# Layer 0 scan: splitting B and C with ScalarE casts and TensorE subtractions

## The diff under test

- The step size: the sigmoid is 0.5 + 0.5 tanh. The factor 0.5 and the offset are folded into the decay's scale and bias, the clamp's bounds and (as a factor 0.5) the weights of B; one VectorE pass over dt goes, and dtu becomes (dt + 1) * u.
- B and C: the copy of the product to bf16 goes to ScalarE; the subtraction of the rounded part is a TensorE product with a negative identity, added on in `pO`; this is done twice, for the middle and the low part. The B/C product is issued before the one for dt.
- The skip D * u: a float32 TensorE product of u with diag(D) begins each half's sum in `pY`, in place of two VectorE passes.

On VectorE:

```diff
                     elif step == 6:
                         eng.wait_ge(dt_tanh_ready, S.nth(i, n))
-                        chain.link(eng.tensor_scalar(dt[n][:, :, :], dt[n][:, :, :], 0.5, 0.5, ALU.mult, ALU.add))
-                        chain.link(eng.tensor_scalar(dt[n][:, :, :], dt[n][:, :, :], 1e-4, 1.0, ALU.max, ALU.min))
-                        eng.tensor_tensor(dtu[n][:, :, :], dt[n][:, :, :], u_in[n][:, :, :], ALU.mult)
-                        eng.wait_ge(bc_in_psum, S.nth(i, n))
-                        chain.link(eng.tensor_copy(bc[n][:, :], pO[:, 0, :]))
-                        chain.link(eng.tensor_tensor(bc_rest[64:128, :], pO[64:128, 0, :], bc[n][64:128, :], ALU.subtract))
-                        chain.link(eng.tensor_copy(bc[n][64:128, :], bc_rest[64:128, :]))
-                        chain.link(eng.tensor_tensor(bc_rest[96:128, :], bc_rest[96:128, :], bc[n][96:128, :], ALU.subtract))
-                        chain.link(eng.tensor_copy(bc[n][96:128, :], bc_rest[96:128, :]))
-                        eng.sem_inc(lane_ready, 1)
+                        chain.link(eng.tensor_scalar(dt[n][:, :, :], dt[n][:, :, :], 2e-4 - 1.0, 1.0, ALU.max, ALU.min))
+                        eng.sem_inc(dt_ready, 1)
+                        eng.scalar_tensor_tensor(out=dtu[n][:, :, :], in0=dt[n][:, :, :], scalar=1.0, in1=u_in[n][:, :, :],
+                                                 op0=ALU.add, op1=ALU.mult)
...
                     eng.wait_ge(y_in_psum, S.nth(i, n))
-                    for h in range(HALVES):
-                        ins = eng.scalar_tensor_tensor(out=y[n][:, h, :], in0=u_in[n][:, h, :], scalar=skip[:, h:h + 1],
-                                                       in1=pY[:, h, :], op0=ALU.mult, op1=ALU.add)
-                    chain.link(ins)
-                    eng.scalar_tensor_tensor(out=y[n][:, :, :], in0=y[n][:, :, :], scalar=0.5, in1=z_gate[n][:, :, :],
+                    eng.scalar_tensor_tensor(out=y[n][:, :, :], in0=pY[:, :, :], scalar=0.5, in1=z_gate[n][:, :, :],
                                              op0=ALU.mult, op1=ALU.mult).then_inc(y_ready, 1)
```

On TensorE:

```diff
+                def less_hi(i, n):
+                    eng.wait_ge(hi_ready, S.nth(i, n))
+                    eng.matmul(pO[:, 0, :], minus_hi[:, :], bc[n][:, :], start=False, stop=True, skip_group_check=True)\
+                       .then_inc(mid_in_psum, 1)
+
+                def less_mid(i, n):
+                    eng.wait_ge(mid_ready, S.nth(i, n))
+                    eng.matmul(pO[:, 0, :], minus_mid[:, :], bc[n][:, :], start=False, stop=True, skip_group_check=True)\
+                       .then_inc(lo_in_psum, 1)
...
                 def sum_states(i, w):
                     n, half, first = unit(w)
+                    if first == 0:
+                        eng.matmul(pY[:, half, :], skip_diag[:, half, :], u_in[n][:, half, :], start=True, stop=False)
                     eng.wait_ge(prod_ready, at(i, w))
...
+                        if w % U == 5:
+                            split(less_hi, i, w, last)
                         if w:
                             sum_states(i, w - 1)
                         elif before is not None:
                             sum_states(before, W_LAST)
+                        if w % U == 6:
+                            split(less_mid, i, w, last)
                         next_b(i, w, last)
```

On ScalarE (step 5 is the tanh of dt):

```diff
                     elif step == 5:
+                        eng.wait_ge(bc_in_psum, S.nth(i, n))
+                        eng.copy(bc[n][:, :], pO[:, 0, :]).then_inc(hi_ready, 1)
                         eng.wait_ge(dt_in_psum, S.nth(i, n))
...
+                def mid(i, n):
+                    eng.wait_ge(mid_in_psum, S.nth(i, n))
+                    eng.copy(bc[n][64:P, :], pO[64:P, 0, :]).then_inc(mid_ready, 1)
+
+                def lo(i, n):
+                    eng.wait_ge(lo_in_psum, S.nth(i, n))
+                    eng.copy(bc[n][96:P, :], pO[96:P, 0, :]).then_inc(bc_ready, 1)
...
                     ins.then_inc(dta_ready, 1)
+                    if between is not None:
+                        between()
                     eng.wait_ge(drive_ready, at(i, w))
...
                     for w in range(LANES * U):
+                        owner = (i, 1) if w < U else (i + 1, 0)
+                        rest = w < U or not last
+                        if rest and w % U == 6:
+                            lo(*owner)
                         if w + 1 < LANES * U:
-                            start_unit(i, w + 1)
+                            start_unit(i, w + 1, (lambda: mid(*owner)) if rest and w % U == 5 else None)
```

More of the change, by code:

```diff
@@ L259, in mamba_stage @@
         bc = [S.sb(f"bc{n}", [P, SEQ], BF16) for n in range(LANES)]
-        bc_rest = S.sb("bc_rest", [P, SEQ])
+        minus_hi = S.sb("minus_hi", [P, P], BF16)
+        minus_mid = S.sb("minus_mid", [P, P], BF16)
+        skip_diag = S.sb("skip_diag", [P, HALVES, P])
+        a_half = S.sb("a_half", [P, HALVES, STATES])
+        a_floor = S.sb("a_floor", [P, HALVES, STATES])
         y = [S.sb(f"y{n}", [P, HALVES, SEQ]) for n in range(LANES)]
@@ L274, in mamba_stage @@
         (weights_in, a_ready, const_ready, xc_in_psum, xc_ready, z_in_psum, z_tanh_ready, z_gate_ready,
-         u_in_psum, u_ready, dt_in_psum, dt_tanh_ready, bc_in_psum, lane_ready, dta_ready, decay_ready,
+         u_in_psum, u_ready, dt_in_psum, dt_tanh_ready, bc_in_psum, hi_ready, mid_in_psum, mid_ready, lo_in_psum,
+         bc_ready, dt_ready, dta_ready, decay_ready,
          b_in_psum, drive_ready, drive_done, c_in_psum, prod_ready, y_in_psum, y_ready, out_in_psum) = (
@@ L278, in mamba_stage @@
                  "weights_in", "a_ready", "const_ready", "xc_in_psum", "xc_ready", "z_in_psum", "z_tanh_ready",
-                 "z_gate_ready", "u_in_psum", "u_ready", "dt_in_psum", "dt_tanh_ready", "bc_in_psum", "lane_ready",
+                 "z_gate_ready", "u_in_psum", "u_ready", "dt_in_psum", "dt_tanh_ready", "bc_in_psum", "hi_ready",
+                 "mid_in_psum", "mid_ready", "lo_in_psum", "bc_ready", "dt_ready",
                  "dta_ready", "decay_ready", "b_in_psum", "drive_ready", "drive_done", "c_in_psum", "prod_ready",
@@ L328, in _ @@
                 eng.tensor_scalar(dt_b[:, :], dt_b[:, :], 0.5, None, ALU.mult)
-                eng.tensor_scalar(a_neg[:, :, :], a_neg[:, :, :], -1.0, None, ALU.mult).then_inc(const_ready, 1)
+                for first in (0, 64, 96):
+                    eng.tensor_scalar(w_bc[:, :, first:first + STATES], w_bc[:, :, first:first + STATES], 0.5, None, ALU.mult)
+                for h in range(HALVES):
+                    eng.tensor_scalar(skip_diag[:, h, :], core.ident[:, :], skip[:, h:h + 1], None, ALU.mult)
+                eng.memset(minus_hi[:, 0:64], 0.0)
+                eng.tensor_scalar(minus_hi[:, 64:P], core.ident[:, 64:P], -1.0, None, ALU.mult)
+                eng.memset(minus_mid[:, 0:96], 0.0)
+                eng.tensor_scalar(minus_mid[:, 96:P], core.ident[:, 96:P], -1.0, None, ALU.mult)
+                eng.tensor_scalar(a_half[:, :, :], a_neg[:, :, :], -0.5, None, ALU.mult)
+                eng.tensor_scalar(a_floor[:, :, :], a_neg[:, :, :], -0.5, 5.0, ALU.mult, ALU.add).then_inc(const_ready, 1)
                 eng.wait_ge(const_ready, 1)
@@ L465, in prepare @@
                         eng.wait_ge(z_gate_ready, S.nth(i, n))
+                        for c in range(HALVES):
+                            ins = eng.matmul(pO[:, 0, :], w_bc[:, c, :], u_in[n][:, c, :], start=(c == 0), stop=(c == HALVES - 1))
+                        ins.then_inc(bc_in_psum, 1)
                         for h in range(HALVES):
@@ L470, in prepare @@
                         ins.then_inc(dt_in_psum, 1)
-                        for c in range(HALVES):
-                            ins = eng.matmul(pO[:, 0, :], w_bc[:, c, :], u_in[n][:, c, :], start=(c == 0), stop=(c == HALVES - 1))
-                        ins.then_inc(bc_in_psum, 1)
+                def less_hi(i, n):
[6 more added lines that the diff above has]
+                       .then_inc(lo_in_psum, 1)
                 def spread_b(i, w):
@@ L477, in spread_b @@
                     if w % U == 0:
-                        eng.wait_ge(lane_ready, S.nth(i, n))
+                        eng.wait_ge(bc_ready, S.nth(i, n))
                     for g in range(GROUP):
@@ L493, in sum_states @@
                         s = first + g
-                        ins = eng.matmul(pY[:, half, :], core.ident[:, :], prod[w % 2][:, g, :], start=(s == 0),
+                        ins = eng.matmul(pY[:, half, :], core.ident[:, :], prod[w % 2][:, g, :], start=False,
                                          stop=(s == STATES - 1))
@@ L505, in project_out, with split @@
                     ins.then_inc(out_in_psum, 1)
+                def split(part, i, w, last):
+                    if w < U:
+                        part(i, 1)
+                    elif not last:
```

(18 more changed lines are left out.)

## The program it belongs to

```python
u = conv(xc) + conv_b
dt = clip(sigmoid(u @ dt_w.T + dt_b), 1e-4, 1.0)
A = -exp(A_log);  Bm = u @ B_w.T;  Cm = u @ C_w.T
# over the steps t, for every channel and state:
dA = exp(clip(dt * A, -5, 5))
state = dA * state + dt * B * u + 1e-6
y = sum(state * C, over states) + D * u
out = (y * silu(z)) @ out_w.T
```

## Baseline

| what | value |
|---|---|
| time, median of three runs | 9178.86 us (9171.59 to 9181.33) |
| the profiled execution's own time | 9176.2 us |
| its span | 9174.6 us |
| first and last scan instruction start at | 56.3 and 1571.4 us |
| 600 to 1400 us: VectorE busy | 754.41 of 800 us |
| 600 to 1400 us: TensorE busy | 637.80 us, granted clock 0.89 |
| 600 to 1400 us: ScalarE busy | 598.39 us |
| scan, mean of one (VectorE, L395) | 2282 ns |
| product with C and drive, means (VectorE, L400, L359) | 1221 and 1218 ns |
| addition and exponential of a unit, means (ScalarE, L579, L581) | 1142 and 1137 ns |

### One profiled run, no edit

How to read it: one execution, slowest core, us unless ns; L and a number is a source line. 1 busy time by engine, 2 the same in 40 slices (tenths; PEclk the granted TensorE clock), 3 DMA queues, 4 the chain that set the end, 5 groups by cost and what they waited for, 6 DMA issues and landing times. The chain is left out here.

```text
span 9174.6 us, 154706 instructions
## 1 busy us (share of the span) xinstructions
PE 7958.6 (87%) x54586; PEld 5654.9 (62%) x54586; DVE 6597.6 (72%) x13012; ACT 5608.4 (61%) x9939; POOL 1519.0 (17%) x1289
## 2 busy tenths in 40 slices
PE   6778786999898888888879999588888888889998
PEld 5666665677675444444557776466665666657666
DVE  7999998677565999999942333777765666567776
ACT  6777776777544888888834443255553555427775
POOL 0000000000121001001001111244431334310002
PEclk9888988999999999999989999799999999989999
DMA  1000000000000122222220000000000000000000
GB/s 32 0 0 0 0 0 3 1 0 0 10 0 17 72 80 75 75 75 80 85 71 0 0 0 2 7 1 0 0 4 7 0 0 0 4 8 1 0 0 21
DMA packets 54628, 167.32 MB, mean 18 GB/s; under 512 B 8074, under 2 KB 31200, under 8 KB 37728
## 3 DMA queue, kind: packets, MB, share of 16 engines
q1 hardware_dynamic: 54496, 165.56, 5.0%
HBM read 157.13 MB, written 8.42 MB: 18 GB/s over the span
## 5 line engine op out<-in xcount | busy, mean ns | idle before, releaser
L1973 ACT ACTIVATE l1a_bond<-l1a_bond,l1a_pos 128x512 f32<-128x512 f32 x1024 | 656.0, 719 | 140.3 <-DVE l1a_bond L1704 139.3
L857 ACT ACTIVATE l1f_hT<-l1f_pH,l1f_b 128x512 f32<-128x512 f32 x512 | 351.9, 687 | 503.8 <-PE l1f_pH L776 495.5
L395 DVE TENSOR_TENSOR_SCAN l0a_state<-l0a_decay,l0a_drive 128x1024 f32<-128x1024 f32 x256 | 584.1, 2282 | 34.0 <-ACT l0a_decay L581 34.0
L1704 DVE TENSOR_TENSOR l1a_bond<-l1a_a_bond,l1a_b_bond_in 128x2048 f32<-128x2048 f32 x256 | 584.8, 2284 | 22.6 <-DVE l1a_prod L1665 12.5
L2480 POOL TENSOR_TENSOR l2t_inv<-l2t_n,minus_half 128x16 f32<-128x16 f32 x128 | 419.9, 3281 | 1041.5 <-DVE l2t_n L2385 1041.3
L711 DVE SCALAR_TENSOR_TENSOR l1f_r<-l1f_pY,l1f_gates,l1f_r 128x128 f32<-128x128 f32 x512 | 144.1, 344 | 623.0 <-PE l1f_pY L784 623.0
L1708 DVE TENSOR_TENSOR l1a_dmg<-l1a_a_dmg,l1a_b_dmg 128x2048 f32<-128x2048 f32 x256 | 584.8, 2284 | 0.0
L1792 PEld LDWEIGHTS l1a_p<-l1a_prod,ident 128*128 128x128 f32 x4096 | 471.5, 193 | 166.5 <-DVE l1a_prod L1665 131.8
L494 PE MATMUL l0a_pY<-l0a_prod,ident 128*128 128x256 f32 x2048 | 564.4, 425 | 1.1 <-DVE l0a_prod L400 1.1
L1792 PE MATMUL l1a_p<-l1a_prod,ident 128*128 128x128 f32 x4096 | 489.3, 278 | 76.0 <-DVE l1a_prod L1665 71.6
L575 ACT ACTIVATE l0a_dta<-l0a_dt,l0a_floor,l0a_a_neg 128x255 f32<-128x255 f32 x1024 | 528.4, 591 | 3.6 <-DVEq L352 3.6
(11 more groups left out here) (475 smaller groups left out, 19525.8 us busy)
## 6 DMA issues: line engine op xcount, KB each, us to landing
l1a_window<-val_rows SPq DMA_DIRECT2D x128, 1024.0 KB, 4.6
val_rows<-l1a_val SPq DMA_DIRECT2D x32, 128.0 KB, 1.9
out<-rows SPq DMA_DIRECT2D x1, 4096.0 KB, 15.9
l1f_w<-L_ffn_W SPq DMA_DIRECT2D x1, 2048.0 KB
l2t_wqkv<-L_ffn_wqkv SPq DMA_DIRECT2D x2, 768.0 KB, 4.5
l0a_w_conv<-L_attn_conv_w SPq DMA_DIRECT2D x1, 1024.0 KB, 5.0
l0a_pick<-bc_pick SPq DMA_DIRECT2D x1, 1024.0 KB, 6.9
l0f_w<-L_ffn_w SPq DMA_DIRECT2D x1, 1024.0 KB, 6.9
```

The lines of the kernel that those rows point to most:

```text
L395: chain.link(eng.tensor_tensor_scan(out=state[k][:, :, :].rearrange("p g s -> p (g s)"), data0=decay[k][:, :, :].rearrange("p g s -> p (g ...
L1704: eng.tensor_tensor(bond[b % RING][:, :, :, :], windows_of(a_bond, b), b_bond_in[:, half, :, :].unsqueeze(1).to_broadcast([P, BATCH, SEQS, ...
L1973: ins = eng.activation(bond[b % RING][:, j, :, :], bond[b % RING][:, j, :, :], ACT.Gelu, bias=pos[:, k:k + 1])
```

## A guess before measuring

VectorE was taken to limit layer 0's scan alone in two stretches, the sixth unit and the sequence's end. 2.6 + 0.95 - 0.5 - 0.7 = 2.35 us, times 32 is 75 us: 9104 us, range 9068 to 9142.

## On the chip

Change in run time: -0.79%.

The kernel went from 9178.5 us to 9103.9 us, the medians of four runs each. The ratio is 0.9921, with a 95% interval of 0.9904 to 0.9939. The change makes it faster by about 75 us.

What follows compares the result with a forecast made beforehand.

Steps and rivals of the forecast that it cites:

- the skip: At the sequence's end: two VectorE passes leave the path, 0.95 us with link; 0.5 us returns as TensorE products.
- The sixth unit: In layer 0's scan: the dt pass and five B/C instructions leave VectorE, 2.6 us a sequence off the path.
- the pass over dt: In the sixth unit: the affine VectorE pass on dt goes, 0.42 us off the path.
- The late copy: In the sixth unit: ScalarE's last copy waits for TensorE's sums, so the decay comes late; 0.7 us a sequence lost.
- The way it could have ended slower: ScalarE/TensorE exchanges fall where TensorE runs slowly: 5.2 us a sequence lost against 2.35 gained, about 9270 us; chance 0.04.
- The clock as a rival cause: In TensorE's gaps: gain comes from its clock; idle products alone save 20 us or more; no chance given.

## Afterwards

### Why the prediction was right in sum, and wrong in the skip

**The main cause.** Splitting B and C on ScalarE and TensorE takes five instructions off VectorE, at a point where VectorE alone held up the next unit. With that split alone the kernel took 9110.8 us against 9178.5 us before: 68 of the 75 us. With the split alone put back on VectorE it took 9132.5 us, 28.5 us more than the change. The forecast of 9104 us named this stretch and met 9103.9 us. To meet it so closely was luck: two of its terms were off and cancelled in part, and the scan stage alone gained 81.7 us in the profiled execution, not 75 us.

**The sixth unit: right.** The forecast took 2.6 us a sequence off the path (2.14 us for the five instructions, 0.42 us for the pass over dt, links besides) and gave 0.7 us back for the copy that now waits behind TensorE's sums. The trace has the drive 2.56 us earlier after the product before it. The late copy costs 0.3 us, not 0.7 us: the forecast added up ScalarE's instructions at full length, where each starts about 0.1 us before the one ahead of it ends, and had the first of them start 0.2 us too late. With split and pass gone, but the skip on VectorE, the sequence fell from 47.53 to 44.82 us. The terms made 1.9 us of that; it was 2.71 us. The late copy's smaller price is half of what is missing; the rest is about what the interval from the fifth to the sixth scan lost, in which VectorE waits for TensorE: 5.57 us instead of 6.16 us.

**The skip: the step that failed.** The forecast had 0.95 us off VectorE, 0.5 us back on TensorE, a gain of 0.45 us a sequence or 14 us. VectorE did win 0.91 us. The price of 0.5 us was taken from products at full clock. The product lies behind a gap: TensorE waits 2.98 us for the normalised rows, and then its granted clock is 0.50 (1.2 GHz) for some three microseconds. The product took 1.06 us there in one sequence, where it takes 0.60 us at full clock, and everything behind it came later. With the skip put back on VectorE, VectorE's waits for the spread of B and for the decay shrank by 1.07 us a sequence, and the kernel was faster than the change, 9092.2 us against 9103.9 us. So the skip as a TensorE product is a loss in this kernel, of 0.15 us a sequence in the stage of one profiled execution each. Where single sequences keep the full clock, it wins 0.91 us and gives 0.43 us back, which is the forecast's balance (the interval before the sixth scan is 5.03 us with the product and 4.60 us without). The mechanism was right, and the clock at which it was priced was not.

**The pass over dt: small by itself.** It lasts 0.46 us, but with the split on ScalarE the late copy takes 0.3 us of that back. One pass more made the stage 0.08 us a sequence longer with the skip on TensorE, and 0.57 us with the skip on VectorE, most of it in the intervals that wait for TensorE.

**The terms do not add up.** The forecast added them as if each counted by itself. But the split alone gives 2.14 us, skip and pass without the split 1.51 us, and all three 2.56 us. What VectorE is spared is won where VectorE holds up the next unit; the two intervals in which it waits for TensorE, before the third and the sixth scan of a sequence, change with TensorE's clock. With the split put back on VectorE, one kernel has sequences of 45.26 us where the clock stays at 1.00 at the output product, and of 47.13 us where it falls. The skip itself shows it: with the pass over dt gone it costs 0.15 us a sequence, with the pass kept it gains 0.34 us (45.39 to 45.05 us). That a small change moves the place where the halved clock meets TensorE's work, and with it these intervals, fits all runs, but was not shown by a run of its own.

**The way it could have ended slower.** The forecast feared that the new exchanges between ScalarE and TensorE would fall where TensorE is slow. They did not: both subtractions took 0.27 us, in all 32 sequences. The halved clock set in near the two places where it had before, at the end of a sequence (about 40 us behind its first scan before, 38 to 41 us after) and around the output product that follows (5 to 6 us behind the next first scan, now 3 to 5 us), and the part that met it was the skip.

**The clock as a rival cause.** With eight idle products a sequence in the two gaps around its sixth and seventh unit, the kernel before had a mean clock of 0.97 for 0.89 and took 9172.0 us, within its uncertainty of the same time. So those gaps getting shorter is not where the gain came from. Nor is it the third gap, before the transposes: behind it the intervals that wait for TensorE are together 0.70 us longer with the change (12.11 us for 11.41 us). With idle products ahead of the transposes and behind the seventh unit's spread of B, the changed kernel took 9042.5 us. TensorE's half speed in those stretches holds back 61 us that the change left lying.

### What to carry to other kernels

Price a product that is moved to TensorE by the granted clock of the place where it will stand, read microsecond by microsecond; the mean of the stage (0.89 here) hides a stretch at 0.50. A pass that leaves a busy engine is worth its length only up to where the next engine takes over, so the parts of a change are to be tried one by one, and in pairs: here one part of three made nine tenths of the gain, and one made a loss beside the other two. Where a short gap is followed by half of TensorE's clock just at the start of its longest unbroken run, products that nobody reads can be worth nearly as much as work saved: 61 us here, beside the 75 us of the change.

### What was not expected of the hardware

- A gap of 2.98 us and a few short transposes are followed by about three microseconds at half clock, although TensorE is busy all through them; four idle products, 1.89 us together, in that gap keep the clock at 1.00 and make the sequence, with four more in the next gap, 1.72 us shorter. The Trainium skill, in "TensorE: Matmul & The Clock Gate", part 1 on the clock gate, says that the array runs at half rate after idleness until it has been kept busy for a while. The rows agree: 0.50 after the gap, 1.00 without it. But not every such gap does it: with the split back on VectorE the clock stayed at 1.00 after a gap of 2.67 us before the transposes and fell after one of 2.80 us.
- ScalarE's copies of 128, 64 and 32 partitions of 256 elements take 0.36, 0.37 and 0.36 us: fewer partitions save no time.
